# A four-layer graph network on one core: in 11 of 392 groups of layer 2 one tile of sender rows is fetched row by row by SyncE

## The chip, the cores and the metric

The kernel runs on one core of a Trainium2 chip. The metric is the device time of one execution in microseconds (us), less is better. The core has five engines that run side by side and meet only at semaphores: TensorE (PE in the profile, its weight loads PEld), VectorE (DVE), ScalarE (ACT), GpSimd (POOL) and SyncE (SP), which computes nothing and issues DMAs. DMAs from every engine run on the same 16 DMA engines.

## The reference

Four graph layers are applied one after the other to `x` (12,500 nodes, 64 features) over the same 200,000 edges, sorted by receiver. The change touches the layer with index 2 alone:

```python
h = jnp.maximum(_layernorm(x, axis=-1), 0.0)
sender_features, receiver_features = h[src], h[dst]
concat = jnp.concatenate([sender_features, receiver_features, edge_attr], axis=-1)
hid = jax.nn.relu(concat @ W1 + b1)                    # [200000, 128]
messages = hid @ W2 + b2                               # [200000, 64]
aggregated = segment_sum(messages, dst) / max(degree, 1)
x = x + aggregated + (h @ Wn + bn)
```

`src` is random over all nodes, so the sender half needs a gather of 200,000 rows from anywhere in a table.

## The kernel before

`layer_phase` runs once for each layer and writes a program for each engine. A layer begins and ends with a barrier of all engines. In layer 2 (`mlp` in the code) two tables in DRAM, made at the end of layer 1, hold every node's share of the first product: `snd_table` (`table[0]`) for senders and `rcv_table` (`table[1]`) for receivers, each row 128 floats, 512 bytes.

Edges are taken in 392 groups of 512 (`GE`), a group in four tiles (`TILES`) of 128 edges, edge `4p + u` of a group on partition `p` of tile `u`. The first 384 groups (`NG`) are unrolled; the last eight go through loops with run-time bounds. For a group `q`, with `g = q % 8`:

- POOL, `gather_group` (L1243): waits until group `q - 8` is summed, since there are eight buffers `msg[g]`, then issues four indirect DMAs (L1249), each of which gathers the 128 sender rows of one tile into `msg[g][:, u, :]`. Each adds 16 to `gathered[g]`, so a group has landed at 64.
- SP, `load_attr_group` and `load_rcv_group` (L1317, L1328): each step `q` waits on TensorE (`flipped`, `pre_ready`) for a buffer to come free, four groups ahead of its use, and issues one load of edge features (L1326) and one of 128 receiver rows (L1330). The address of the latter is in a register; eight such values are read every eight steps by `load_ordered` (L1209).
- PE, `flip` and `hidden` (L2005, L2015): turn the selection matrix and the edge features, and make the edge and receiver parts of 512 hidden rows in a PSUM bank `pre_ps`. `hidden` of `q + 1` comes before `sum_up` of `q`.
- DVE, `add_sender` (L1662): waits for `pre_ready` and for `gathered[g]`, and adds the gathered rows onto `pre_ps` in one 128x512 operation (L1666). In the same step follow the selection matrix of group `q + 3` (L1658) and the addition of the group before into the layer's sums (`add_sums`, L1678).
- ACT, `relu` (L1454); PE, `sum_up` (L2041): the hidden rows are clipped and summed by receiver, which frees `msg[g]`.

At fixed steps, work on blocks of 896 finished nodes is put between the groups (`parts_at`); it has vector operations on two SBUF inputs among others.

Of the kernel before, what the change touches and what calls it, by code (L numbers as in the profile page):

```python
# [7 lines left out]
I32 = mybir.dt.int32  # L8
ALU = mybir.AluOpType
# [3 lines left out]
SP_ENGINE = mybir.EngineType.SP  # L13
# [3 lines left out]
P = 128  # L17
D = 64
FE = 32
H = 128  # L20
RELS = 16
DEG = D + FE
N = 12500
# [9 lines left out]
TILES = 4  # L33
GE = P * TILES
PER = 8
# [910 lines left out]
def layer_phase(nc, sem, layer, env):  # L946
    name = f"layer{layer}_"
    mlp = layer == 2
# [6 lines left out]
    table, next_table = env["tables"][layer], env["tables"][nxt]  # L955
# [17 lines left out]
    NG = NIT * PER  # L973
# [12 lines left out]
    for b in range(NB - 1):  # L986
        if not dense:
            first_step[b] = BLOCK_ENDS[b] - FIRST * PER
        else:
            ready = 0  # L990
            for k, n in enumerate(SEQUENCE):
                cols, held, node, _ = PANELS[n]
# [19 lines left out]
    gathered = [sem(name + f"gathered{g}") for g in range(PER)]  # L1012
# [8 lines left out]
        attr_ready = sem(name + "attr_ready")  # L1021
    if mlp:
        rcv_in = [sem(name + f"rcv_in{g}") for g in range(PER)]
        flipped = sem(name + "flipped")
        flip_ready = sem(name + "flip_ready")
        pre_ready = sem(name + "pre_ready")
        pre_added = sem(name + "pre_added")
        relu_ready = sem(name + "relu_ready")
# [23 lines left out]
    SLOT_PER, SLOT, DONE = 1, 1 + PER - SLOTS, 1 + PER  # L1052
# [27 lines left out]
    with ExitStack() as scope:  # L1080
        def sb(n, shape, dt=F32):
            return scope.enter_context(nc.sbuf_tensor(name + n, shape, dt))

        def ps(n, shape=(P, 512), dt=F32):
            return scope.enter_context(nc.psum_tensor(name + n, list(shape), dt))
# [8 lines left out]
        if mlp:  # L1094
            sum_ps = [ps(f"sum_ps{i}") for i in range(2)]
            window_iota = ps("window_iota")[:, 0:P]
            sel_bf = [sb(f"sel_bf{j}", [P, TILES, P], BF16) for j in range(SLOTS)]
            sel_t = [sb(f"sel_t{i}", [P, TILES * P]) for i in range(2)]
            attr_t = [sb(f"attr_t{i}", [P, P]) for i in range(2)]
            rcv = [sb(f"rcv{j}", [P, H]) for j in range(SLOTS)]  # L1100
            flip_ps = ps("flip_ps")
            sel_ps = flip_ps[:, 0:TILES * P // 2].bitcast(BF16)
            attr_ps = flip_ps[:, TILES * P // 2:TILES * P // 2 + P]
            pre_ps = [ps(f"pre_ps{i}") for i in range(2)]
        else:
            sum_ps = [ps(f"sum_ps{i}") for i in range(2)]
            window_iota = ps("window_iota")[:, 0:P]
# [24 lines left out]
        if build:  # L1132
# [27 lines left out]
            units_before, u, spent = [0], 0, 0  # L1160
# [11 lines left out]
            for k, ends in enumerate(STRIP_UNITS):  # L1172
                q = min(q for q in range(NG) if units_before[q + 1] >= ends)
# [10 lines left out]
        def load_passes(eng):  # L1184
            return eng.value_load(env["passes"][0:1, 0:1], min_val=1, max_val=MAX_PASSES)

        def load_last(eng):
            return eng.value_load(control["last"][0:1, 0:1], min_val=1, max_val=ITERS)
# [10 lines left out]
        def load_bases(engine_type, p, group, count=PER, highest=N - 1):  # L1199


            _, values = nc.values_load_multi_w_load_instructions(
                env["base_row"][0:1, bass.ds(group, count)], engines=[engine_type], min_val=0, max_val=N - 1)
            return [nc.s_assert_within(v + p * P, min_val=0, max_val=highest,
                                       skip_runtime_bounds_check_because="the table is zero where p is not")
                    for v in values]

        def load_ordered(engine_type, group):
            _, values = nc.values_load_multi_w_load_instructions(  # L1209
                env["ordered_row"][0:1, bass.ds(group, PER)], engines=[engine_type], min_val=0, max_val=NPAD,  # L1210
                skip_runtime_bounds_check_because="the table holds nodes, or the spare columns behind them")
            return values
# [25 lines left out]
        with nc.Block() as block:  # L1238
            @block.gpsimd
            def _(pool):  # L1240
                of = table[0] if mlp else table

                def gather_group(q):  # L1243
                    g, group = q % PER, FIRST * PER + q
                    padding = group * GE >= E
                    pool.wait_ge(summed, q + SLOT_PER)
                    for u in range(1 if padding else TILES):
                        at = group * TILES + u
                        nc.gpsimd.indirect_dma_start(  # L1249
                            msg[g][:, u, 0:2 * D if dense else width], None, of,  # L1250
                            bass.IndirectOffsetOnAxis(ap=idx[:, at:at + 1], axis=0),
                        ).then_inc(gathered[g], 16 * TILES if padding else 16)

                def gather_slot(n, r, g):
                    pool.wait_ge(idx_in[g], r * 16 + 16)
                    pool.wait_ge(summed, n * PER + g + SLOT_PER)
                    pool.sem_inc(gather_begun, 1)
                    for u in range(TILES):
                        nc.gpsimd.indirect_dma_start(
                            msg[g][:, u, 0:2 * D if dense else width], None, of,  # L1260
                            bass.IndirectOffsetOnAxis(ap=idx_slot[g][:, u:u + 1], axis=0),
                        ).then_inc(gathered[g], 16)

                for q in range(NG):
                    gather_group(q)
                last = load_last(pool)
                with pool.Fori(0, load_passes(pool)) as p:
                    with pool.Fori(0, last) as i:
                        for g in range(PER):
                            gather_slot(NIT + p * ITERS + i, p * ITERS + i, g)  # L1270

            @block.sync
            def _(sp):
# [54 lines left out]
                def load_rcv_group(q, base):  # L1328
                    sp.wait_ge(pre_ready, q + 1)
                    sp.dma_start(rcv[q % SLOTS][:, :], table[1][bass.ds(base, P), :]  # L1330
                                 ).then_inc(rcv_in[q % PER], 16)

                def store_strip(k):
                    cols, at, _, _ = STRIPS[k]
                    sp.wait_ge(evacuated, STRIP_UNITS[k])
                    sp.dma_start(counts[at:at + P * HI * cols].rearrange("(p w) -> p w", p=P),
                                 strip[k % STAGES][:, 0:HI * cols]).then_inc(counts_stored[k % STAGES], 16)

                def load_piece(s):
                    cols, held, _, at = PANELS[SEQUENCE[s // PIECES]]  # L1340
                    h0 = s % PIECES * PIECE
                    w = min(PIECE, HI - h0) * cols
                    of = counts[at:at + held * P * HI * cols].rearrange("(s p w) -> p s w", s=held, p=P)
                    if s >= RING:
                        sp.wait_ge(piece_done, CUTS * (s - RING + 1))
                    sp.dma_start(piece[s % RING][:, 0:held * w].rearrange("p (s w) -> p s w", s=held),
                                 of[:, :, h0 * cols:h0 * cols + w]).then_inc(piece_in[s % RING], 16)
# [24 lines left out]
                if dense:  # L1372
                    for s in range(RING, len(PANELS) * PIECES):
                        load_piece(s)
                if mlp:
                    for q in range(NG):
                        if q % PER == 0:
                            bases = load_ordered(SP_ENGINE, q)
                        load_attr_group(q)
                        load_rcv_group(q, bases[q % PER])  # L1380
                    bases = load_bases(SP_ENGINE, 0, first * PER, SLOTS)
                    for g in range(SLOTS):
                        load_attr(NIT, first, g, bases[g])
                    sp.sem_inc(branch_begun, 1)
                last = load_last(sp)
                with sp.Fori(0, load_passes(sp)) as p:
                    with sp.Fori(0, last) as j:
                        n = NIT + p * ITERS + j
                        i = nc.s_assert_within(first + j, min_val=0, max_val=ITERS - 1,
                                               skip_runtime_bounds_check_because="first + last is ITERS")  # L1390
# [230 lines left out]
            def _(dve):  # L1621
# [40 lines left out]
                def add_sender(n, g):  # L1662
                    dve.wait_ge(pre_ready, n * PER + g + 1 + SLOTS)
                    dve.wait_ge(gathered[g], (n + 1) * TILES * 16)
                    rows_of = msg[g][:, :, :].rearrange("p u f -> p (u f)")
                    nc.vector.tensor_tensor(rows_of, pre_ps[g % 2][:, :], rows_of, ALU.add).then_inc(pre_added, 1)  # L1666

                def select_group(q):
                    select(q // PER, FIRST + q // PER, q % PER, P if mlp else span_of(FIRST * PER + q))
# [313 lines left out]
                if mlp:  # L1983
                    first = nc.s_assert_within(load_first(dve), min_val=0, max_val=ITERS - 1,
                                               skip_runtime_bounds_check_because="the table holds iterations")
# [233 lines left out]
```

## Time and profile before

| | us |
|---|---|
| median of 3 runs | 5246.6 |
| lowest, highest | 5243.54, 5247.61 |
| the profiled execution | 5244.34 |
| its span, first to last instruction | 5242.5 |

Busy shares over the whole span: PE 73%, weight loads 52%, DVE 45%, ACT 38%, POOL 70%; the 16 DMA engines moved 127 GB/s in the mean. Layer 2 takes the stretch from about 2800 to 4790 us. Register, branch, semaphore and DMA-issuing instructions of SP and ACT are not counted as busy; they have rows of their own, marked SPq or ACTq. An indirect DMA issued by POOL counts as POOL's work for as long as POOL makes its descriptors. Times to landing are counted from the issue.

### The profile page before, as it was taken

What the parts mean: (1) busy time and instruction counts of PE and PEld (TensorE: products, weight loads), DVE (VectorE), ACT (ScalarE), POOL (GpSimd) and SP (SyncE); (2) the same over time, 40 slices, a digit from 0 to 9 for tenths busy, and PEclk for the clock granted to TensorE, in tenths of its full rate; (3) what the DMA queues carried; (4) which work ended last, traced back from release to release, by engine and by line L of the source; (5) the groups of instructions that cost most, each with busy time, mean ns of one, the idle gap of its engine ahead of it and who ended that gap; (6) DMA issues with size and microseconds to landing.
All of it is one profiled execution on the core that took longest, in us unless ns stands there. A gap on an engine that the chain in (4) does not pass through costs nothing. (4 is left out here: it accounts for less than half of the span.)

```text
span 5242.5 us, 72102 instructions
## 1 busy us (share of the span) xinstructions
PE 3842.8 (73%) x23400; PEld 2715.2 (52%) x23401; DVE 2367.4 (45%) x6319; ACT 1975.8 (38%) x3506; POOL 3689.3 (70%) x3892
## 2 busy tenths in 40 slices
PE   5757767777777777679985666767777767777897
PEld 3346656555444444435544555555565556664444
DVE  7679866555545555433434222323333333333222
ACT  4513445455555556401112333333333344441000
POOL 3377777777777777767724777777777777776774
PEclk8855556556655566689997999999999999998998
DMA  7712333333333333378862222323333333336886
GB/s 245 293 36 63 104 89 102 90 105 103 103 104 104 104 106 107 92 231 279 267 194 70 79 80 79 83 80 83 83 83 82 83 83 86 82 86 188 278 277 196
DMA packets 484150, 665.96 MB, mean 127 GB/s; under 512 B 136237, under 2 KB 334184, under 8 KB 475603
## 3 DMA queue, kind: packets, MB, share of 16 engines
q1 hardware_dynamic: 292961, 451.27, 25.0%
q0 software_dynamic: 122848, 181.25, 14.7%
q10 hardware_dynamic: 67986, 28.96, 2.1%
q8 instruction: 191, 3.13, 0.2%
q14 instruction: 164, 1.34, 0.1%
HBM read 478.95 MB, written 187.16 MB: 127 GB/s over the span
## 5 line engine op out<-in xcount | busy, mean ns | idle before, releaser
L1249 POOL DMA_INDIRECT layer_msg<-snd_table,idx_src x1536 | 1456.7, 948 | 596.3 <-issue 464.2
L1249 POOL DMA_INDIRECT layer_msg<-rel_table,idx_rel x1536 | 1475.9, 961 | 487.2 <-issue 458.7
L2041 PE MATMUL layer_sum_ps<-layer_sel,layer_msg 128*128 128x128 f32 (+13 forms) x6912 | 1040.2, 300 | 1031.7 <-DVE layer_hidden_acc L1678 541.5
L2041 PEld LDWEIGHTS layer_sum_ps<-layer_sel,layer_msg 128*97 128x97 f32 (+2 forms) x6912 | 943.8, 217 | 1221.4 <-issue 1166.8
L1477 ACT CAST layer_strip<-layer_unit_ps 128x700 fp8e4<-128x700 f32 (+4 forms) x1035 | 865.8, 883 | 911.8 <-PE layer_unit_ps L2082 787.7
L2082 PE MATMUL layer_unit_ps<-layer_frame_hot,layer_low_hot 128*128 128x200 bf16 (+6 forms) x4500 | 857.1, 360 | 151.1 <-ACT layer_strip L1477 86.9
L1666 DVE TENSOR_TENSOR layer_msg<-layer_pre_ps,layer_msg 128x512 f32<-128x512 f32 x392 | 271.0, 691 | 1275.2 <-DMA layer_msg<-snd_table,idx_src 1198.2
L2101 PE MATMUL layer_panel_ps<-layer_piece,layer_pairs 128*128 128x504 fp8e4 (+3 forms) x3136 | 701.8, 379 | 26.7 <-DMA layer_piece<-counts 26.7
L1249 POOL DMA_INDIRECT layer_msg<-h_table,idx_src x576 | 553.1, 960 | 228.0 <-issue 169.2
L2082 PEld LDWEIGHTS layer_unit_ps<-layer_frame_hot,layer_low_hot 128*128 128x128 bf16 x4500 | 496.1, 144 | 408.9 <-ACT layer_strip L1477 267.0
L1747 DVE TENSOR_SCALAR layer_frame_hot<-count_iota,frame_key 128x392 bf16<-128x392 f16 (+6 forms) x2250 | 588.9, 330 | 0.0
L2024 PEld LDWEIGHTS layer_pre_ps<-layer_rcv,layer_sel_t 128*128 128x128 f32 x3144 | 438.4, 202 | 212.8 <-issue 212.8
L1454 ACT ACTIVATE layer_msg<-layer_msg 128x512 f32<-128x512 f32 x392 | 247.2, 631 | 641.7 <-DVE layer_msg L1666 641.6
L2101 PEld LDWEIGHTS layer_panel_ps<-layer_piece,layer_pairs 128*128 128x128 f16 x3136 | 300.0, 98 | 357.6 <-issue 37.5
L2021 PE MATMUL layer_pre_ps<-w_edge,layer_attr_t 128*128 128x512 f32 x786 | 442.3, 647 | 0.0
L2024 PE MATMUL layer_pre_ps<-layer_rcv,layer_sel_t 128*128 128x128 f32 x3144 | 434.1, 283 | 0.0
L1678 DVE TENSOR_TENSOR acc<-acc,layer_sum_ps 64x72 f32 (+13 forms) x552 | 114.0, 207 | 651.4 <-PE layer_sum_ps L2041 639.3
L1741 DVE TENSOR_TENSOR layer_low_hot<-low_key,layer_window_iota 128x512 bf16<-128x512 bf16 x563 | 381.3, 677 | 15.3 <-PE layer_unit_ps L2082 15.2
L1444 ACT COPY layer_attr_t<-layer_flip_ps 128x128 f32<-128x128 f32 x394 | 104.4, 265 | 563.2 <-PE layer_flip_ps L2013 559.7
L1658 DVE TENSOR_TENSOR layer_sel_bf<-rel_dst,layer_window_iota 128x512 bf16<-128x512 f32 x395 | 267.0, 677 | 5.8 <-PE layer_sum_ps L2041 4.7
L1450 ACT CAST layer_sel<-layer_sel_bf 128x512 f32<-128x512 bf16 x394 | 237.8, 604 | 0.0
L1445 ACT CAST layer_sel_t<-layer_flip_ps 128x512 f32<-128x512 bf16 x394 | 233.3, 592 | 0.0
(257 smaller groups left out, 3269.3 us busy)
## 6 DMA issues: line engine op xcount, KB each, us to landing
layer_piece<-counts SPq DMA_DIRECT2D x48, 1575.0 KB
layer_attr<-in_edge_attr_dram SPq DMA_DIRECT2D x790, 64.0 KB
rel_table<-first_rows SPq DMA_DIRECT2D x98, 512.0 KB, 4.6
counts<-layer_strip SPq DMA_DIRECT2D x32, 1543.5 KB
layer_piece<-counts SPq DMA_DIRECT2D x24, 1600.0 KB
layer_piece<-counts SPq DMA_DIRECT2D x18, 1562.5 KB
layer_rcv<-rcv_table SPq DMA_DIRECT2D x396, 64.0 KB, 1.8
counts<-layer_strip SPq DMA_DIRECT2D x16, 1568.0 KB
```

Source lines behind the costliest of these rows:

```text
L1249: nc.gpsimd.indirect_dma_start(msg[g][:, u, 0:2 * D if dense else width], None, of, bass.IndirectOffsetOnAxis(ap=idx[:, at:at + 1], axis=0 ...
L1454: nc.scalar.activation(msg[g][:, :, :], msg[g][:, :, :], ACT.Relu).then_inc(relu_ready, 1)
L1477: nc.scalar.copy(to[:, :, col:col + w].rearrange("p (v h) c -> p v h c", v=2), of.rearrange("p v (h c) -> p v h c", c=w), saturate=False). ...
L1658: nc.vector.tensor_tensor(to[:, :, 0:span], rel.unsqueeze(2).to_broadcast([P, TILES, span]), window_iota[:, 0:span].unsqueeze(1).to_broadc ...
L1666: nc.vector.tensor_tensor(rows_of, pre_ps[g % 2][:, :], rows_of, ALU.add).then_inc(pre_added, 1)
L1741: nc.vector.tensor_tensor(low_hot[k % HOT][:, :, :], low_key[:, k * TILES:(k + 1) * TILES].unsqueeze(2).to_broadcast([P, TILES, P]), windo ...
L1747: last = nc.vector.tensor_scalar(frame_hot[k % HOT][:, t % TILES, HOT_END - HI * width:HOT_END], count_iota[:, 0:HI * width], frame_key[:, ...
L2021: nc.tensor.matmul(pre_ps[g % 2][:, :], attr_t[g % 2][:, :], w_edge[:, :], start=True, stop=False)
L2024: last = nc.tensor.matmul(pre_ps[g % 2][:, u * H:(u + 1) * H], sel_t[g % 2][:, u * P:(u + 1) * P], rcv[j][:, :], start=False, stop=u == TI ...
L2041: last = nc.tensor.matmul(sum_ps[g % 2][0:rows, 0:span], msg[g][:, u, 0:rows], sel[j][:, u, 0:span], start=u == 0, stop=u == TILES - 1)
L2082: last = nc.tensor.matmul(to[:, half, :, at:at + width], low_hot[k % HOT][:, t % TILES, :], hot[:, half * HALF_ROWS * width:(half + 1) * H ...
L2101: last = nc.tensor.matmul(panel_ps[k % 2][:, 0:held * cols].rearrange("p (s c) -> p s c", s=held), pairs[:, w // KW, (w % KW) * 2 * D:(w % ...
```

## The change

In the 11 groups q = 36, 68, ..., 356 POOL gathers three tiles instead of four; its third indirect DMA adds 32 to `gathered[g]` in place of 16, so that the wait for 64 stands. The fourth tile's 128 rows are fetched by SP into one of two new buffers `last_rows`. SP does this over the 32 steps before, four rows in each of its steps 0 to 351: it reads four sender numbers into registers from a list `row_idx` in SBUF (itself loaded from `src`, one 2 KB DMA for each 32 steps) and issues four DMAs of one row each, which count on a semaphore `rows_in`. The last rows of a tile are issued in SP's step `q - 5`. DVE's add of such a group waits for `rows_in` too and is split in two: 128 columns from `last_rows`, 384 from `msg[g]`.

```diff
--- before.py
+++ after.py
@@ -1021,6 +1021,8 @@
         attr_ready = sem(name + "attr_ready")
     if mlp:
         rcv_in = [sem(name + f"rcv_in{g}") for g in range(PER)]
+        row_idx_in = [sem(name + f"row_idx_in{j}") for j in range(2)]
+        rows_in = [sem(name + f"rows_in{j}") for j in range(2)]
         flipped = sem(name + "flipped")
         flip_ready = sem(name + "flip_ready")
         pre_ready = sem(name + "pre_ready")
@@ -1098,6 +1100,10 @@
             sel_t = [sb(f"sel_t{i}", [P, TILES * P]) for i in range(2)]
             attr_t = [sb(f"attr_t{i}", [P, P]) for i in range(2)]
             rcv = [sb(f"rcv{j}", [P, H]) for j in range(SLOTS)]
+            ROWS, ROW_STEPS, ROW_LEAD = P // 32, 32, 36
+            by_rows = {m * ROW_STEPS + ROW_LEAD: m for m in range((NG - 1 - ROW_LEAD) // ROW_STEPS + 1)}
+            last_rows = [sb(f"last_rows{j}", [P, H]) for j in range(2)]
+            row_idx = [sb(f"row_idx{j}", [1, GE], I32) for j in range(2)]
             flip_ps = ps("flip_ps")
             sel_ps = flip_ps[:, 0:TILES * P // 2].bitcast(BF16)
             attr_ps = flip_ps[:, TILES * P // 2:TILES * P // 2 + P]
@@ -1244,12 +1250,14 @@
                     g, group = q % PER, FIRST * PER + q
                     padding = group * GE >= E
                     pool.wait_ge(summed, q + SLOT_PER)
-                    for u in range(1 if padding else TILES):
+                    by_sp = mlp and q in by_rows
+                    for u in range(1 if padding else TILES - 1 if by_sp else TILES):
                         at = group * TILES + u
                         nc.gpsimd.indirect_dma_start(
                             msg[g][:, u, 0:2 * D if dense else width], None, of,
                             bass.IndirectOffsetOnAxis(ap=idx[:, at:at + 1], axis=0),
-                        ).then_inc(gathered[g], 16 * TILES if padding else 16)
+                        ).then_inc(gathered[g], 16 * TILES if padding else
+                                   32 if by_sp and u == TILES - 2 else 16)
 
                 def gather_slot(n, r, g):
                     pool.wait_ge(idx_in[g], r * 16 + 16)
@@ -1329,6 +1337,25 @@
                     sp.wait_ge(pre_ready, q + 1)
                     sp.dma_start(rcv[q % SLOTS][:, :], table[1][bass.ds(base, P), :]
                                  ).then_inc(rcv_in[q % PER], 16)
+
+                def load_row_idx(m):
+                    q = m * ROW_STEPS + ROW_LEAD
+                    of = env["src"][q * GE:(q + 1) * GE].rearrange("(a e) -> a e", a=1)
+                    sp.dma_start(row_idx[m % 2][:, :], of).then_inc(row_idx_in[m % 2], 16)
+
+                def load_rows(m, part):
+                    if part == 0:
+                        sp.wait_ge(row_idx_in[m % 2], 16 * (m // 2) + 16)
+                        if m >= 2:
+                            sp.wait_ge(pre_added, (m - 2) * ROW_STEPS + ROW_LEAD + DONE)
+                    _, values = nc.values_load_multi_w_load_instructions(
+                        row_idx[m % 2][:, :].rearrange("a (p u) -> a u p", u=TILES)[
+                            :, TILES - 1, part * ROWS:(part + 1) * ROWS], engines=[SP_ENGINE], min_val=0,
+                        max_val=N - 1, skip_runtime_bounds_check_because="src holds nodes")
+                    for n, v in enumerate(values):
+                        p = part * ROWS + n
+                        sp.dma_start(last_rows[m % 2][p:p + 1, :], table[0][bass.ds(v, 1), :]
+                                     ).then_inc(rows_in[m % 2], 16)
 
                 def store_strip(k):
                     cols, at, _, _ = STRIPS[k]
@@ -1373,11 +1400,17 @@
                     for s in range(RING, len(PANELS) * PIECES):
                         load_piece(s)
                 if mlp:
+                    load_row_idx(0)
                     for q in range(NG):
                         if q % PER == 0:
                             bases = load_ordered(SP_ENGINE, q)
                         load_attr_group(q)
                         load_rcv_group(q, bases[q % PER])
+                        m, part = divmod(q, ROW_STEPS)
+                        if m < len(by_rows):
+                            load_rows(m, part)
+                            if part == 0 and m + 1 < len(by_rows):
+                                load_row_idx(m + 1)
                     bases = load_bases(SP_ENGINE, 0, first * PER, SLOTS)
                     for g in range(SLOTS):
                         load_attr(NIT, first, g, bases[g])
@@ -1663,7 +1696,14 @@
                     dve.wait_ge(pre_ready, n * PER + g + 1 + SLOTS)
                     dve.wait_ge(gathered[g], (n + 1) * TILES * 16)
                     rows_of = msg[g][:, :, :].rearrange("p u f -> p (u f)")
-                    nc.vector.tensor_tensor(rows_of, pre_ps[g % 2][:, :], rows_of, ALU.add).then_inc(pre_added, 1)
+                    m = by_rows.get(n * PER + g) if isinstance(n, int) else None
+                    if m is not None:
+                        dve.wait_ge(rows_in[m % 2], 16 * P * (m // 2 + 1))
+                        own = slice((TILES - 1) * H, TILES * H)
+                        nc.vector.tensor_tensor(rows_of[:, own], pre_ps[g % 2][:, own], last_rows[m % 2][:, :], ALU.add)
+                        rows_of = rows_of[:, 0:own.start]
+                    nc.vector.tensor_tensor(rows_of, pre_ps[g % 2][:, 0:rows_of.shape[1]], rows_of,
+                                            ALU.add).then_inc(pre_added, 1)
 
                 def select_group(q):
                     select(q // PER, FIRST + q // PER, q % PER, P if mlp else span_of(FIRST * PER + q))
```

## Rows read from the trace of the kernel before

**Rows 1.** Busy time of each engine by stretches (instructions in brackets).

```profile
core 0: us, PE busy (x) PEld busy (x) DVE busy (x) ACT busy (x) POOL busy (x), PEclk, DMA share, GB/s
2300.00:2500.00 200.00, 194.14 (x1093) 103.68 (x1092) 76.20 (x200) 28.26 (x63) 152.34 (x157) 1.00 0.84 276
2800.00:2810.00 10.00, 0.00 (x0) 0.00 (x0) 7.27 (x2) 0.00 (x0) 7.55 (x8) 0.50 0.39 89
2800.00:4725.00 1925.00, 1366.72 (x9258) 1099.14 (x9258) 656.59 (x1303) 750.82 (x1597) 1456.77 (x1537) 0.94 0.31 83
```

**Rows 2.** What touches `snd_table` (ns min/median/max), and who waited for it (us, times).

```profile
L1249 POOL DMA_INDIRECT layer_msg<-snd_table,idx_src x1536: 940/944/1347, 2800.1 to 4723.7; - x192
...
  DVE layer_msg L1666: 1201.4, 351
```

**Rows 3.** Timeline of POOL in layer 2 (start, duration, idle before in brackets).

```profile
2800.09 0.94 POOL L1249 DMA_INDIRECT layer_msg<-snd_table,idx_src  x1 [128.41 <-PEq L1992]
...
4689.76 0.94 POOL L1249 DMA_INDIRECT layer_msg<-snd_table,idx_src  x1 [0.30 <-issue]
...
4718.47 0.94 POOL L1249 DMA_INDIRECT layer_msg<-snd_table,idx_src  x1 [0.30 <-issue]
...
4723.69 0.94 POOL L1249 DMA_INDIRECT layer_msg<-snd_table,idx_src  x1 [0.30 <-issue]
```

**Rows 4.** Waits from 3300 to 4300 us: POOL's (us in total, times, longest).

```profile
POOL layer_msg L1249 <- issue: 241.7, 793, 0.3
```

**Rows 5.** Waits from 3300 to 4300 us: SP's queue.

```profile
SPq L1330 <- PE layer_pre_ps L2024: 794.8, 200, 9.7
```

**Rows 6.** Timeline of all engines: a group's last gather and its add.

```profile
3503.55 0.95 POOL L1249 DMA_INDIRECT layer_msg<-snd_table,idx_src  x1 [0.30 <-issue]
...
3506.13 0.69 DVE L1666 TENSOR_TENSOR layer_msg<-layer_pre_ps,layer_msg 128x512 f32<-128x512 f32 x1 [3.35 <-DMA layer_msg<-snd_table,idx_src]
```

**Rows 7.** Timeline of DVE as layer 2 starts.

```profile
2825.50 0.69 DVE L1666 TENSOR_TENSOR layer_msg<-layer_pre_ps,layer_msg 128x512 f32<-128x512 f32 x1 [1.21 <-PE layer_pre_ps L2024]
...
2828.48 0.69 DVE L1666 TENSOR_TENSOR layer_msg<-layer_pre_ps,layer_msg 128x512 f32<-128x512 f32 x1 [1.21 <-PE layer_pre_ps L2024]
```

**Rows 8.** Timeline of SP as layer 2 starts: receiver loads of steps 0 and 3.

```profile
2806.27 0.36 SPq L1330 DMA_DIRECT2D layer_rcv<-rcv_table  x1
...
2809.31 0.34 SPq L1330 DMA_DIRECT2D layer_rcv<-rcv_table  x1
```

**Rows 9.** Timeline of SP in the set-up: DMAs whose SBUF side is one row.

```profile
10.60 0.43 SPq L422 DMA_DIRECT2D wc<-in_L_gnn_b_dram  x1
...
13.57 0.25 SPq L422 DMA_DIRECT2D wc<-in_L_gnn_b_dram  x1
...
18.64 0.84 SPq L424 DMA_DIRECT2D xs<-in_x_dram  x1
...
35.18 1.66 SPq L436 DMA_DIRECT2D packed<-pad_i  x1
```

**Rows 10.** Lines L1209, L1191, L1330 on SP: register loads and work (ns min/median/max).

```profile
L1209 SPq TENSOR_LOAD <-ordered_row x48: 520/525/544, 2805.1 to 4661.9; - x48
...
L1191 SPq TENSOR_LOAD <-first x4: 277/290/485, 247.0 to 4802.5; - x4
...
L1330 SPq FUSED_REGOPS  x384: 37/37/47, 2806.1 to 4700.9; - x192
L1330 SPq MOVE layer_rcv<-rcv_table x384: 29/29/38, 2806.2 to 4700.9; - x192
```

**Rows 11.** Two DVE additions of a PSUM and an SBUF input (ns min/median/max).

```profile
L1666 DVE TENSOR_TENSOR layer_msg<-layer_pre_ps,layer_msg x392: 690/691/694, 2820.4 to 4768.8; 128x512 f32<-128x512 f32 x196
...
L1678 DVE TENSOR_TENSOR layer_hidden_acc<-layer_hidden_acc,layer_sum_ps x392: 275/280/289, 2824.0 to 4771.6; 128x128 f32 x196
```

**Rows 12.** Timeline of all engines: POOL beside a DVE operation on two SBUF inputs.

```profile
3352.80 0.68 DVE L1820 SCALAR_TENSOR_TENSOR xs<-layer_sq,ordered,xs 128x448 f32<-128x448 f32 x1
...
3353.07 1.23 POOL L1249 DMA_INDIRECT layer_msg<-snd_table,idx_src  x1 [0.30 <-issue]
```

## The prediction

> **What bounds the kernel now.** I read the busy times by stretches first. In layer 2 POOL is busy 1456.77 of 1925 us with 1537 instructions, PE 1366.72, no other engine half as long as the stretch [rows 1]. Neither share says "full", so the next view is POOL's own timeline: its gathers follow each other at a fixed beat, 0.94 us of work and 0.30 us in front of it [rows 3]. The view of waits tells whether that gap is a wait for another engine: of some 800 gaps in 1000 us, 793 are put down to "issue", 241.7 us, none longer than 0.3 us [rows 4]. POOL waits for nobody; the gap belongs to the instruction. So POOL's real beat is 1.25 us for a gather, it is full, and no idle share on the page is to be had back. The other side of the same coin: DVE's add waited 351 times for the gathered rows, 1201.4 us [rows 2]. The reader is to see this in one group: the gather that starts at 3503.55 is over at 3504.50, and the add of that group starts at 3506.13 after 3.35 us of idling [rows 6]; the add trails the last gather by 1.6 us, with all else long ready. Every group leaves the pipeline when POOL lets it. A gather taken from POOL in this layer is therefore worth its whole beat, if the rest keeps up and nothing else gets slower.
>
> **What a gather is worth.** From 4689.76 to 4718.47 us lie 23 beats, 28.71 us, 1.248 us each; over the layer, from 2800.09 to 4723.69, lie 1535 beats, 1.253 us each [rows 3]. The difference is gathers beside vector operations with two SBUF inputs, such as one of 1.23 us where the median is 0.944 [rows 12, 2]. A group of four costs POOL 5.01 us.
>
> **The change part by part.**
>
> *POOL.* 11 gathers go: 11 x 1.248 = 13.7 us. The third gather of those groups adds 32 to its semaphore instead of 16; no row shows such an increment in this layer. Bounds: nothing, or one more gap of 0.30 us for each, 11 x 0.30 = 3.3 us, which is the same as saying that only the 0.944 us of work goes away, 11 x 0.944 = 10.4 us. With the layer's mean beat the gain is 11 x 1.253 = 13.8 us. I take 13.7, since the gaps are alike everywhere and look like the instruction's own, and keep 10.4 and 13.8 as ends.
>
> *SP.* In 352 steps it gets four register loads and four DMAs more. Is there room? SP waits 794.8 us in 200 steps on its receiver loads, 3.97 us a step [rows 5]. The other way round: where it waited for nothing, as the layer starts, receiver loads of steps 0 to 3 lie (2809.31 - 2806.27) / 3 = 1.01 us apart [rows 8]; with the load of eight base rows every eight steps, 0.525 / 8 = 0.07 [rows 10], a step costs 1.08 us. POOL's pace after the change is (31 x 5.013 + 3.76) / 32 = 4.97 us a step. So 3.89 us are free.
>
> What fills them: a register load costs SP 0.28 us for one value and 0.525 for eight [rows 10]; the four values here stand four words apart, so it may be one instruction or four: 0.28 to 1.16 us. DMAs with a one-row SBUF side were issued in 0.25 to 0.43 us in the set-up's undisturbed places [rows 9]; the register work on the address is 0.07 us [rows 10], and my estimate between instructions is as much again: 0.39 to 0.57 us a row, 1.6 to 2.3 for four. Together 1.8 to 3.4 us, a step of 2.9 to 4.5 us. It fits at both ends, with 0.5 to 2.1 us to spare, and I cost it at nothing. SP's own loads shift by at most 3.4 us within a step, and each is issued four groups, some 20 us, ahead of its use. If this cover is gone, the receiver load is what comes late, `hidden` waits for it, and all 352 steps go at SP's pace (first rival).
>
> The Trainium skill, "DMA: Bandwidth & Descriptors", section "Latency and other measured facts", gives a register load a floor of about 600 ns. By it four separate loads would take 2.4 us and the step 5.0 to 5.8 us, just beyond POOL's pace; the 277 ns of the rows lie under that floor, so I go by the rows.
>
> *The start.* Steps 0 to 3 are run back to back before the first group is done, and now each is longer, with one wait for the list in step 0. Their loads end up to some 4 x 3.4 = 14 us later. The adds then go at 2.98 us apart [rows 7], not yet held by gathers; slowed to SP's 4.5 they stay under POOL's 5.01, so POOL, eight buffers ahead, sees nothing: its gather 8 starts at about 2840 us, 20 us after the first add of the layer (2820.4, first start in [rows 11]). Nothing.
>
> *The rows' arrival.* The last four rows are issued five steps, some 25 us, before the group's add. Nothing, unless SP lags by more than that.
>
> *DVE.* A 128-column add with one PSUM and one SBUF input takes 0.280 us, a 512-column one 0.691 [rows 11]; between them 384 columns come to 0.55, so the split add costs 0.83, 0.14 more, in 11 groups. It is hidden by DVE's idle time before the add. These adds read one SBUF input like the add before, so they don't bring POOL the delay of [rows 12].
>
> *After a short group* the next is ready 3.76 us later instead of 5.01. With the gathers ahead the chain of adds ran at 2.98 us [rows 7], 3.12 with the longer add: it follows, so each 1.25 us reaches the end of the layer. The last eight groups, the node work behind them and layer 3 only move.
>
> **Sum.** The profiled execution takes 5244.3 us: 5244.3 - 13.7 = 5230.6. It lies 2.3 us under the median of 5246.6, so for the median I forecast 5232.9 us, a gain of 0.26%. About 0.2%, 10.5 us, is what can be told from no change; the forecast lies 3.2 us beyond that.
>
> **Rivals.**
>
> *SP becomes the bound (slower).* It decides from a row price of (3.89 - 1.16) / 4 = 0.68 us to (3.89 - 0.28) / 4 = 0.90 us, register work included. Against it: the prices above. For it: single-row DMAs of the set-up that took 0.84 and 1.66 us [rows 9]. At 0.84 + 0.14 a row, with one load, a step is 1.08 + 0.28 + 3.92 = 5.28 us, and 352 x (5.28 - 5.01) = 95 us are lost: 5342 us. At 1.66 it would be 8.56 us a step, 352 x 3.55 = 1250: about 6496 us. The Trainium skill, same page, "Rules for kernel authors", says to coalesce small transfers, since under 64 KB one pays mostly overhead; the fixed 2 us of a DMA that its section "Anatomy of one DMA" gives for GpSimd's queue, if SP stood in them, would make 8 us a step. Against that the trace has two DMAs a step at a 1.01 us pace [rows 8], so SP doesn't stand in them.
>
> *POOL's beat gets longer.* 1408 small DMAs more could delay the making of descriptors. 13.7 / 1525 = 9 ns a gather cancel the gain (5246.6 us). In the busiest stretch of layer 1, DMA engines 84% busy, a gather took 152.34 / 157 = 0.970 us against 0.948 in layer 2 [rows 1]; 22 ns more for all 1525 would be 34 us, 5267 us in all. Against it: in the first 10 us of layer 2, where SP issues without a pause, eight gathers took 7.55 us, 0.944 each [rows 1].
>
> *The gain goes under (no change).* The add of a short group, or of the next, is held by something else by then, node work above all, and POOL's lead only grows: 5246.6 us. Against it: 3.35 us of idling before an add [rows 6] are more than twice the 1.25 us won.
>
> **How the numbers follow.** The forecast 0.76; SP the bound 0.09; POOL's beat 0.07 (0.04 without a telling difference, 0.03 slower); the gain going under 0.08. The forecast's own range is 5230 to 5237 us: gains of 13.8 and 10.4, widened by the spread of the runs shown (3.1 us under their median and 1.0 above). It holds about 0.74; up to 5247 come the partial gains and the case of no change, so 5229 to 5247 holds 8 in 10. Of the forecast 0.03 lies at the low end, under 0.2%. Faster 0.73, within 0.2% 0.03 + 0.04 + 0.08 = 0.15, slower 0.09 + 0.03 = 0.12.
>
> **What would show it.** 1525 gathers on `snd_table` in the unrolled part, a median of 0.944 us and gaps of 0.30; POOL's last of them 13.7 us earlier after its first; SP's wait on L1330 shrunk from 3.97 to between 0.5 and 2.1 us a step; no wait of DVE for the new rows. The prediction is wrong if single rows cost SP over 0.68 us, or if a gather's mean rises by 9 ns.

## The result and the profile after

The changed kernel took 5235.65 us in the median of 9 runs (5229.09 to 5238.61); the kernel before, beside it, 5247.61 us (5243.54 to 5252.64, 9 runs). The ratio is 0.9972, 95% interval 0.9962 to 0.9983: 12.0 us by the medians, 0.28% by the ratio. The forecast was 5232.9 us, a gain of 13.7 us. The profiled execution of the changed kernel took 5229.09 us, its span 5227.0 us.

POOL's gathers in the changed kernel, all that touches `snd_table` (ns min/median/max), and who waited for it (us, times):

```profile
L1256 POOL DMA_INDIRECT layer_msg<-snd_table,idx_src x1525: 940/944/1336, 2799.3 to 4709.6; - x191
...
L1357 SPq DMA_DIRECT2D layer_last_rows<-snd_table x1408: 224/244/303, 2807.7 to 4530.0; - x176
...
  DVE layer_msg L1705: 1107.5, 325
  DVE layer_msg L1703: 2.3, 1
```

There are 11 gathers fewer, with the same shortest and median time as in [rows 2]. DVE still waits for gathers, 1107.5 us against 1201.4. POOL's timeline, the first and the last gather of the unrolled part:

```profile
2799.34 0.94 POOL L1256 DMA_INDIRECT layer_msg<-snd_table,idx_src  x1 [129.06 <-PEq L2032]
...
4709.58 0.94 POOL L1256 DMA_INDIRECT layer_msg<-snd_table,idx_src  x1 [0.30 <-issue]
```

From the first start to the last are 1910.24 us, before 4723.69 - 2800.09 = 1923.60 [rows 3]: 13.36 us less. This stretch is the cleanest measure of the change. The span is 15.5 us shorter, though this execution is the fastest of the nine; 0.75 of that lie before the first gather of layer 2 and 1.4 behind the last, in work that the change doesn't touch. The mean beat is 1910.24 / 1524 = 1.2535 us, before 1.2532.

Did POOL now wait for something? The waits from 3300 to 4300 us (us in total, times, longest):

```profile
POOL layer_msg L1256 <- issue: 241.1, 791, 0.3
...
POOL layer_msg L1256 <- PE layer_sum_ps L2081: 2.1, 7, 0.3
```

As in [rows 4], none of its gaps is longer than 0.3 us. The few put down to TensorE are no longer than the others, so nothing was waited out in them. SP's queue in the same stretch:

```profile
SPq L1338 <- PE layer_pre_ps L2064: 220.1, 123, 8.5
SPq L1334 <- PE layer_flip_ps L2053: 3.7, 12, 0.4
```

Before, the wait for the receiver loads came to 794.8 us [rows 5]; 571 us of it, 2.8 us in each of some 201 steps, are filled with rows now, and 1.1 us a step are left. What fills them is seen as the layer starts, where SP runs without a wait:

```profile
2814.36 0.35 SPq L1338 DMA_DIRECT2D layer_rcv<-rcv_table  x1
2815.98 1.53 SPq L1357 DMA_DIRECT2D layer_last_rows<-snd_table  x4
2817.57 0.37 SPq L1334 DMA_DIRECT2D layer_attr<-in_edge_attr_dram  x1
2818.12 0.36 SPq L1338 DMA_DIRECT2D layer_rcv<-rcv_table  x1
```

A step costs 3.76 us where it cost 1.01 [rows 8]. Four rows take 1.53 us with the register work between them, 1.59 up to the next load: about 0.40 each. The 1.27 us between the end of the receiver load and the first row hold the register load of four sender numbers (ns min/median/max):

```profile
L1351 SPq TENSOR_LOAD <-layer_row_idx x352: 859/1046/1888, 2806.7 to 4527.5; - x176
```

Last, a short group (q = 36) in the timeline of all engines. Its three gathers start at 2979.16, 2980.41 and 2981.65:

```profile
2980.45 0.69 DVE L1705 TENSOR_TENSOR layer_msg<-layer_pre_ps,layer_msg 128x512 f32<-128x512 f32 x1 [3.45 <-DMA layer_msg<-snd_table,idx_src]
...
2981.65 0.95 POOL L1256 DMA_INDIRECT layer_msg<-snd_table,idx_src  x1 [0.30 <-issue]
...
2982.91 0.94 POOL L1256 DMA_INDIRECT layer_msg<-snd_table,idx_src  x1 [0.30 <-issue]
...
2984.23 0.29 DVE L1703 TENSOR_TENSOR layer_msg<-layer_pre_ps,layer_last_rows 128x128 f32<-128x128 f32 x1 [2.30 <-issue]
2984.44 0.55 DVE L1705 TENSOR_TENSOR layer_msg<-layer_pre_ps,layer_msg 128x384 f32<-128x384 f32 x1
...
2989.21 0.69 DVE L1705 TENSOR_TENSOR layer_msg<-layer_pre_ps,layer_msg 128x512 f32<-128x512 f32 x1 [3.43 <-DMA layer_msg<-snd_table,idx_src]
```

The short group's add follows the one before it after 3.78 us, the next add after 4.98: POOL's 3.75 and 5.0. The gap behind the third gather, the one that adds 32, is 0.30 us like every other. DVE's wait before the short add is marked "issue"; it ends 1.6 us after the last gather's end, like the other adds, and the row DMAs stand nowhere as what an add waited for. Of the 11 short adds eight follow their last gather so, by 1.6 to 1.8 us; the other three came later, since they waited for TensorE's product (us, times):

```profile
  PE layer_pre_ps L2064: 8.4, 3
```

Behind these three the next add follows after 3.2 to 4.0 us in place of 5, so the time is made up.

### The profile page after: what moved, and what is told of

It is laid out like the page before. It is cut to its first block and busy times, and to the rows that moved or that the text cites. A ratio compares the mean times of both kernels' runs of the same rounds, so it can differ in the third digit from the quotient of the medians.

```text
span 5227.0 us, 76684 instructions
## 1 busy us (share of the span) xinstructions
PE 3841.5 (73%) x23386; PEld 2714.6 (52%) x23401; DVE 2365.6 (45%) x6330; ACT 1973.2 (38%) x3506; POOL 3679.2 (70%) x3881
## 5 line engine op out<-in xcount | busy, mean ns | idle before, releaser
L1705 DVE TENSOR_TENSOR layer_msg<-layer_pre_ps,layer_msg 128x512 f32<-128x512 f32 (+1 forms) x392 | 269.6, 688 | 1226.3 <-DMA layer_msg<-snd_table,idx_src 1104.2
```

The lines of the kernel that those rows point to most:

```text
L1705: nc.vector.tensor_tensor(rows_of, pre_ps[g % 2][:, 0:rows_of.shape[1]], rows_of, ALU.add).then_inc(pre_added, 1)
```

## The experiments

Each ratio is against the kernel before, run beside it on the same chip. Two theories stood against each other throughout: that POOL's beat alone sets the layer's pace while SP's work is hidden, and that the 1408 small DMAs cost something which eats part of the gain.

**Three gathers alone.** The rows, their list and the 128-column add are left out; the fourth tile of the 11 groups keeps what its buffer held. Edits to the changed kernel:

```diff
-                    load_row_idx(0)
...
-                        if m < len(by_rows):
-                            load_rows(m, part)
-                            if part == 0 and m + 1 < len(by_rows):
-                                load_row_idx(m + 1)
...
-                        dve.wait_ge(rows_in[m % 2], 16 * P * (m // 2 + 1))
...
-                        nc.vector.tensor_tensor(rows_of[:, own], pre_ps[g % 2][:, own], last_rows[m % 2][:, :], ALU.add)
```

> POOL gathers three tiles in the 11 groups and nothing takes the place of the fourth: SP fetches no rows and no list, and the add of such a group covers 384 columns only, so the fourth tile of 11 groups is left out of the hidden rows. Theory (POOL's beat is the bound, SP's work is hidden): the same as the changed kernel, 11 x 1.248 = 13.7 us under the kernel before, about 5234 us. Rival (the 1408 small DMAs lengthen POOL's beat or the chain): this one gains clearly more than the changed kernel, over 3 us more.

Measured: 5233.85 us (8 runs) against 5247.76 (18 runs); ratio 0.9971, interval 0.9960 to 0.9981. The changed kernel's ratio is 0.9972. With nothing in the gathers' place the gain is the same. The gathers of this kernel:

```profile
L1256 POOL DMA_INDIRECT layer_msg<-snd_table,idx_src x1525: 940/944/1399, 2806.4 to 4716.0; - x191
```

4716.0 - 2806.4 = 1909.6 us, 0.6 us less than with the rows.

**Rows alone.** SP fetches the rows and DVE waits for them, but POOL gathers all four tiles and the add uses those.

```diff
-                    by_sp = mlp and q in by_rows
+                    by_sp = False
...
                         dve.wait_ge(rows_in[m % 2], 16 * P * (m // 2 + 1))
-                        own = slice((TILES - 1) * H, TILES * H)
-                        nc.vector.tensor_tensor(rows_of[:, own], pre_ps[g % 2][:, own], last_rows[m % 2][:, :], ALU.add)
-                        rows_of = rows_of[:, 0:own.start]
```

> SP fetches the rows of the 11 tiles and DVE waits for them, but POOL still gathers all four tiles and the add uses the gathered ones. Theory (SP's work is hidden): no difference from the kernel before, 5247 us, POOL's beat 1.248 to 1.253 us as before, SP's step at the layer's start 3.75 us in place of 1.01. Rival (small DMAs lengthen POOL's beat): slower; 9 ns a gather would be 14 us, 5261 us.

Measured: 5248.93 us (11 runs) against 5247.76; ratio 1.0002, interval 0.9993 to 1.0011. The rows cost nothing that can be told. The gathers:

```profile
L1256 POOL DMA_INDIRECT layer_msg<-snd_table,idx_src x1536: 940/944/1345, 2799.8 to 4723.4; - x192
```

From first to last 1923.6 us, to 0.1 us what it is without the rows. The two halves of the change thus stand apart: the whole gain is POOL's, and SP's part is free at this load.

Free isn't the same as without a trace. DVE's waits for TensorE's product before the add (us, times), of the kernel before, rows alone, three gathers alone and the changed kernel:

```profile
  PE layer_pre_ps L2024: 69.0, 28
...
  PE layer_pre_ps L2061: 110.4, 42
...
  PE layer_pre_ps L2057: 89.1, 35
...
  PE layer_pre_ps L2064: 113.9, 44
```

With the rows the product more often comes after the gathers. POOL, up to eight groups ahead, waited for none of it, so this time goes out of DVE's wait for gathers and not out of the gain.

**Eight rows a step.** Twice the rows in half the steps, 23 short groups instead of 11.

```diff
-            ROWS, ROW_STEPS, ROW_LEAD = P // 32, 32, 36
+            ROWS, ROW_STEPS, ROW_LEAD = 8, 16, 20
```

> Eight rows a step over 16 steps, so 23 groups with three gathers, the list read as in the changed kernel (values four words apart). Theory (SP becomes the bound once its step exceeds POOL's mean pace, here (15 x 5.013 + 3.76) / 16 = 4.93 us): SP's step is about 1.1 own work, 8 x 0.26 = 2.1 of register load, 8 x 0.40 = 3.2 of rows, 6.4 us; 368 steps x (6.4 - 5.01) = 510 us slower, about 5757 us, with DVE and PE waiting on the receiver rows. Rival (only POOL's beat counts): 23 x 1.248 = 28.7 us gained, 5219 us.

Measured: a single run, 5738.67 us, 491 us slower; 510 were expected. SP's step at the start, and the waits from 3300 to 4300 us:

```profile
2821.65 0.36 SPq L1338 DMA_DIRECT2D layer_rcv<-rcv_table  x1
...
2827.85 0.36 SPq L1338 DMA_DIRECT2D layer_rcv<-rcv_table  x1
```

```profile
DVE layer_msg L1705 <- PE layer_pre_ps L2064: 624.8, 143, 7.7
...
POOL layer_msg L1256 <- PE layer_sum_ps L2081: 260.7, 102, 5.6
```

A step is 6.2 us, more than POOL's 4.93. The receiver load comes late, DVE waits for TensorE, and POOL, for the first time here, waits up to 5.6 us for a summed group. This is the slower rival of the prediction, made to happen.

**The list side by side, four rows.** The strided register load is the longest single instruction of SP's step. Here a strided DMA picks the fourth tile's numbers out of `src`, so that neighbours are loaded.

```diff
-                    of = env["src"][q * GE:(q + 1) * GE].rearrange("(a e) -> a e", a=1)
-                    sp.dma_start(row_idx[m % 2][:, :], of).then_inc(row_idx_in[m % 2], 16)
+                    of = env["src"][q * GE:(q + 1) * GE].rearrange("(p u) -> u p", u=TILES)[TILES - 1:TILES, :]
+                    sp.dma_start(row_idx[m % 2][:, 0:P], of, allow_slow_non_contiguous=True).then_inc(row_idx_in[m % 2], 16)
...
-                        row_idx[m % 2][:, :].rearrange("a (p u) -> a u p", u=TILES)[
-                            :, TILES - 1, part * ROWS:(part + 1) * ROWS], engines=[SP_ENGINE], min_val=0,
+                        row_idx[m % 2][:, part * ROWS:(part + 1) * ROWS], engines=[SP_ENGINE], min_val=0,
```

> The changed kernel with the list's numbers side by side, nothing else. Theory: the register load of four falls from 0.86 to 1.05 us to about 0.38 us and SP's step at the layer's start from 3.75 to about 3.1 us; the time stays that of the changed kernel, about 5234 us, since SP's step was hidden. Rival (SP's step had a part in the time): faster than the changed kernel by more than 3 us.

Measured: a single run, 5239.51 us beside 5250.41 of the kernel before, 10.9 us less; no telling from the changed kernel's 12.0. The register load and the gathers:

```profile
L1351 SPq TENSOR_LOAD <-layer_row_idx x352: 302/488/790, 2809.6 to 4533.6; - x176
...
L1256 POOL DMA_INDIRECT layer_msg<-snd_table,idx_src x1525: 940/945/1328, 2802.4 to 4714.9; - x191
```

Half the time for the load, and nothing won that a single run can tell; from first to last gather are 1912.5 us, 2.3 more than in the changed kernel. That SP's shorter step gained no time fits SP being hidden.

**The same list, eight and seven rows a step.** With that list and `ROWS, ROW_STEPS, ROW_LEAD = 8, 16, 20` (23 short groups), and `7, 19, 23` (19 short groups, the last step of a tile with two rows).

> Eight rows a step over 16 steps, 23 groups, but the list holds the fourth tile's 128 numbers side by side (a strided DMA from src picks them), so one register load reads eight neighbours. Theory (a register load of neighbours costs 0.525 us as for the eight base rows, the strided one about 0.26 us a value): SP's step is 1.1 + 0.53 + 3.2 + 0.07 = 4.9 us, at the edge of POOL's 4.93: between the full gain of 28.7 us (5219 us) and, if the step comes to 5.0 us, a loss of a few us against that full gain up to 24 (5243 us). Rival (the load costs by the value however they lie): as with the strided list, some 500 us slower.

> Seven rows a step over 19 steps, 19 groups with three gathers, the list with its numbers side by side. Theory: SP's step is 1.1 + 0.49 + 7 x 0.40 + 0.07 = 4.5 us, under POOL's mean pace of 4.95, so the whole 19 x 1.248 = 23.7 us come, about 5224 us. Rival (SP already costs something at this load): less than 13.7 us gained, or a loss.

Measured: 5347.64 us, ratio 1.0192 (1.0178 to 1.0206), and 5417.36 us, ratio 1.0314 (1.0300 to 1.0328). Both expectations were missed, and seven rows are slower than eight. The register loads say why, first that of eight rows, then that of seven:

```profile
L1351 SPq TENSOR_LOAD <-layer_row_idx x368: 526/712/748, 2812.1 to 4761.5; - x184
```

```profile
L1351 SPq TENSOR_LOAD <-layer_row_idx x361: 469/1653/1700, 2815.3 to 4807.0; - x181
```

Eight neighbours cost 0.71 us here, not the 0.525 of the base rows [rows 10]; seven, which start at multiples of seven, cost 1.65, about as much as strided ones (eight with the strided list took 1.85). Two loads of seven from this run, the first at offset 21, the second at offset 28:

```profile
L1351 SPq TENSOR_LOAD <-layer_row_idx x1: 1657/1657/1657, 2937.5 to 2937.5; - x1
...
L1351 SPq TENSOR_LOAD <-layer_row_idx x1: 1126/1126/1126, 2943.1 to 2943.1; - x1
```

So it is all through the run: a load of seven that starts at a multiple of four takes some 1.12 us, any other 1.65, and each 0.18 less in the steps that load the base rows too. Offset and count both matter, since seven at a good offset still cost more than eight. SP's step with seven rows:

```profile
2826.62 0.36 SPq L1338 DMA_DIRECT2D layer_rcv<-rcv_table  x1
...
2832.24 0.36 SPq L1338 DMA_DIRECT2D layer_rcv<-rcv_table  x1
```

5.62 us against the 4.5 that I had worked out and POOL's 4.95. With eight rows the first and the last row tell the mean step:

```profile
L1356 SPq DMA_DIRECT2D layer_last_rows<-snd_table x2944: 224/228/446, 2812.8 to 4765.3; - x197
```

Some (4765.3 - 2812.8) / 368 = 5.3 us, 0.3 over POOL's old 5.01; times 368 that is 110 us, about the 100 us measured. As the layer starts, a step takes 5.07 us:

```profile
2828.06 0.36 SPq L1338 DMA_DIRECT2D layer_rcv<-rcv_table  x1
...
2833.13 0.36 SPq L1338 DMA_DIRECT2D layer_rcv<-rcv_table  x1
```

The dearer load, 0.19 us, is what this step exceeds the 4.9 worked out by; the other 0.2 of the mean lie in single longer steps and are not put down to instructions. The theory's condition was not met, so it isn't refuted; the price put into it was wrong.

**Less to gather everywhere.** From group 8 on POOL gathers three tiles, or two, of every group of the unrolled part, and nothing fetches the others, so that their groups lack them in the hidden rows. Edit to the first experiment (for two tiles POOL's loop and the add are cut by one tile more, and the second gather adds 48):

```diff
-            by_rows = {m * ROW_STEPS + ROW_LEAD: m for m in range((NG - 1 - ROW_LEAD) // ROW_STEPS + 1)}
+            by_rows = {q: q for q in range(PER, NG)}
```

> POOL gathers three tiles in each of the groups 8 to 383 of layer 2, nothing fetches the fourth and the add covers 384 columns: the fourth tile of 376 groups is left out of the hidden rows. Theory (POOL's beat is the bound down to the free pace of the chain of adds, 2.98 us a group): 376 x 1.248 = 469 us less, about 4778 us. Rival (the chain of adds or the node work holds at a longer pace than 3.76 us): less gained, DVE waiting on TensorE instead of gathers.

> As before with two gathers a group from group 8 on, the third and fourth tile of 376 groups left out of the hidden rows. Theory (two gathers take 2.50 us, less than the free pace of 2.98 us, so the next bound shows): 376 x (5.01 - 2.98) = 764 us less, about 4483 us or somewhat more with the node work, POOL waiting for summed groups and DVE for TensorE. Rival (POOL is the bound still): 376 x 2.50 = 938 us less, about 4309 us.

Measured, a single run each: 4784.06 and 4545.31 us, beside 5250.41. The first is 466 us less (469 expected): a gather is still worth its beat when every group is short. The second is 705 us less (764 expected, 938 by POOL's beat). Its waits from 3000 to 3800 us:

```profile
DVE layer_msg L1698 <- PE layer_pre_ps L2057: 285.2, 239, 1.5
POOL layer_msg L1256 <- PE layer_sum_ps L2074: 239.0, 255, 2.3
```

POOL waits in every group, so the next bound is the chain through TensorE and DVE, at some (1923.6 - 705) / 384 = 3.2 us a group with the node work in it. Between 5.01 and 3.2 us lies what this layer can win at most by sparing POOL: the adds of that run cover 256 columns alone, and nothing fetches what is left out.

**Spread evenly, eight numbers a load.** The same list, with loads of eight at multiples of eight, whenever the last are used up; 128 rows over 20 steps (18 short groups) or 18 steps (21).

```diff
+                    for p in range(part * P // ROW_STEPS, (part + 1) * P // ROW_STEPS):
+                        if p % 8 == 0:
+                            _, row_values[0:8] = nc.values_load_multi_w_load_instructions(
+                                row_idx[m % 2][:, p:p + 8], engines=[SP_ENGINE], min_val=0, max_val=N - 1,
+                                skip_runtime_bounds_check_because="src holds nodes")
+                        sp.dma_start(last_rows[m % 2][p:p + 1, :], table[0][bass.ds(row_values[p % 8], 1), :]
+                                     ).then_inc(rows_in[m % 2], 16)
```

> The list's numbers side by side, eight read by one register load whose offset is a multiple of eight, whenever the last eight are used up; 128 rows spread evenly over 20 steps (six or seven each), 18 groups with three gathers. Theory (SP is hidden as long as its mean step is under POOL's mean pace, here (19 x 5.013 + 3.76) / 20 = 4.95 us): own work 1.1 + 0.1, loads 16 x 0.71 / 20 = 0.57, rows 6.4 x 0.40 = 2.56: 4.3 us a step, so 18 x 1.248 = 22.5 us gained, about 5226 us. Rival (any SP step over that of the changed kernel costs time): less than 13.7 us gained, or a loss as with seven rows.

> The same with 128 rows over 18 steps, 21 groups with three gathers. Theory: 1.2 + 16 x 0.71 / 18 + 7.1 x 0.40 = 4.7 us a step under a pace of 4.94: 21 x 1.248 = 26.2 us gained, about 5222 us. Rival (SP is already the bound at the edge, as with eight rows, where the step was 5.1 us and more): some of the gain lost or a loss; at 5.1 us a step 378 x 0.09 = 33 us slower than before.

Measured against 5251.5 us: 5231.05 us, ratio 0.9957 (0.9944 to 0.9971), and 5224.88 us, ratio 0.9947 (0.9933 to 0.9960). By the medians 20.5 and 26.6 us less; 22.5 and 26.2 were expected. Both beat the kernel before, and the second lies 0.25% under the changed kernel by the ratios. It is at its edge, as its waits from 3300 to 4300 us tell, SP's queue and then the engines, and its rows:

```profile
SPq L1334 <- PE layer_flip_ps L2052: 0.2, 1, 0.2
```

```profile
DVE layer_msg L1704 <- PE layer_pre_ps L2063: 536.5, 180, 6.2
POOL layer_msg L1256 <- issue: 237.6, 779, 0.3
```

```profile
L1356 SPq DMA_DIRECT2D layer_last_rows<-snd_table x2688: 224/228/561, 2815.0 to 4684.4; - x192
```

SP waits no more. Its step is (4684.4 - 2815.0) / 378 = 4.95 us, not the 4.7 worked out: level with POOL's 4.94, so that the expected time came with a step that had no room left. DVE waits for TensorE in place of gathers, while none of POOL's gaps is longer than before: SP trails, and POOL's eight buffers take it up. Its gathers, in a profiled execution that was the slowest of the five:

```profile
L1256 POOL DMA_INDIRECT layer_msg<-snd_table,idx_src x1515: 939/945/1392, 2807.0 to 4708.9; - x190
```

From first to last are 1901.9 us, 21.7 less than in the kernel before; 21 beats are 26.2.

## Why the prediction was right

*POOL's beat.* Right. 11 gathers were to bring 13.7 us; the stretch from first to last gather is 13.36 us shorter, 14.0 with the rows left out. The gaps went with the gathers, so of the ends 10.4 and 13.8 the upper one holds: the third gather's 32 costs nothing. The run times alone could not tell the ends apart: the interval of 0.17 to 0.38% is some 9 to 20 us. That the median of 5235.65 lies in the 5230 to 5237 forecast took some luck too: the range was widened by the spread of three runs, 4 us, and nine runs of the changed kernel spread over 9.5.

*SP has room.* Right, at other prices than I had in the middle. A row costs 0.40 us (0.39 to 0.57 forecast), the load of four 0.86 to 1.05 (0.28 to 1.16): a strided list is read at about 0.25 us a number. The base rows' load didn't stay at its old price: 0.79 us in the median in the changed kernel, 0.525 before [rows 10].

```profile
L1215 SPq TENSOR_LOAD <-ordered_row x48: 525/789/893, 2804.9 to 4649.8; - x48
```

The step is 3.76 us (2.9 to 4.5), the rest 1.1 us (0.5 to 2.1). The Trainium skill's floor of 600 ns for a register load ("DMA: Bandwidth & Descriptors", "Latency and other measured facts") isn't one here: four neighbours took 302 ns at the least, four strided numbers 859. The same page's advice to coalesce small transfers ("Rules for kernel authors") did not bind here: with SP idle 4 us a step [rows 5], 128 rows one by one cost nothing that the run with rows alone could tell.

*The start, the rows' arrival, the split add.* Hidden, as forecast: 0.29 + 0.55 us for the add (0.83 forecast), no add ended by a row. The rows had more time than I gave them: the last ones of a tile are issued 42 to 47 us before its add, not 25 (for q = 36 from 2937.57 on, the add starts at 2984.23), since SP's step `q - 5` itself runs four groups ahead.

*A short group's 1.25 us reaches the end.* Right: adds 3.78 us apart, with 3.76 forecast (three of the 11 were held by TensorE's product and caught up), and the free pace of the chain in the run with two gathers is 3.2 us with the node work, under 3.76.

*The rivals.* SP as the bound is real once its step exceeds POOL's pace of some 4.95 us; three runs got there and lost 0.1 to 0.5 ms. A longer beat of POOL from small DMAs is refuted at this load: 1923.6 us from first to last gather with and without them. In the spread version of 21 groups the mean beat is (4708.9 - 2807.0) / 1514 = 1.256 us, 3 ns over that of before. About half of that lies in more gathers lengthened beside the node work's vector operations (31 of over 0.96 us, 26 before); the rest wasn't tried. That the gain goes under is refuted as a whole, and seen in small in the three adds that came late.

## What to carry to other kernels

An engine that is 70% busy can be full: look at the gap in front of its instructions, and whether anything releases it. Work moved off such an engine is worth its whole beat, gap included, as long as the step of the queue that takes it stays within the bound's pace; past that point the loss is paid in every step and is many times the gain. Price the small things by their layout too: with some seven rows a step, register loads of eight neighbours in place of seven were the difference between a loss of 3% and a gain of 0.5%.

## What the runs showed of the hardware that was not expected

A register load on SP costs by how its numbers lie, in the unrolled steps (median): four neighbours at multiples of four 0.49 us, eight at multiples of eight 0.71, four strided 1.05, eight strided 1.85, seven neighbours 1.12 at a multiple of four and 1.65 elsewhere. It also costs by what SP does around it: the load of the eight base rows took 0.525 [rows 10] and 0.79 with the rows between, and a step's second load is 0.18 us cheaper than the same load alone in its step (four strided 0.86 against 1.05). Why wasn't tried.

A DMA of one 512-byte row holds SP for 0.224 to 0.303 us, less than a load of 128 rows (0.35 to 0.36), and 1408 of them left the making of descriptors on POOL untouched, 940 ns at the least and 944 in the median with and without.
